# Full-height last products, one set of statistics for two normalisations, and one order of the two streams per engine

## The diff under test

There are three parts. The last product of every `up` and `qk` result uses all 128 rows: the stacked tail weights get their low part in rows 64 to 127 for every column block, and the moving operand is the low part of the duplicated tail. Each result is then five products of one shape, one after the other, in one function (`weights_first`), and no product is issued ahead for the next result. In the second attention layer the step `renorm` goes: one set of statistics of `r1` gives both factors, 1/sqrt(v + eps) for the kept value and 1/sqrt(v(1 + eps) + eps^2) for the twice normalised one, and `nx` is made from `r1` directly; the kept value is written in a later step, `keep`. Each of the four engines gets an interleaving string of its own.

```diff
--- before.py
+++ after.py
@@ -37,7 +37,7 @@
     steps = []
     for L in range(2):
         steps += [("gather", L, 0)] if L == 0 else []
-        steps += [("stats", L, 0)] + ([("renorm", L, 0)] if L else []) + [("norm", L, 0), ("turn", L, 0)]
+        steps += [("stats", L, 0), ("norm", L, 0), ("turn", L, 0)] + ([("keep", L, 0)] if L else [])
         steps += [("qk", L, i) for i in range(3)] + [("v", L, i) for i in range(2)]
         steps += [("peak", L, t) for t in range(T + 1)]
         for t in range(T + 1):
@@ -63,16 +63,11 @@
 FFN = ffn_steps()
 
 
-def merged_order():
-
-    order = ORDER
-    n_a, n_f = order.count("A"), order.count("F")
-    order += "A" * (len(ATT) - n_a) + "F" * (len(FFN) - n_f)
-    assert order.count("A") == len(ATT) and order.count("F") == len(FFN)
-    return order
-
-
-ORDER = "AFFFFFAFFFAFAFFAFAAAAFAFFFFFAFFAFAFFAAFAFFAAFAAFFAFAFFAFFAFFAAFAFFAFAFFAFAAAAAFAFFAFAFAFFAAFFFAFAAAAFAFAFAFFAFAFAFAFF"
+PE_ORDER = "FAFFFFFFAFAFAFAFAAAFFAFFFFAFFFAFAFFAFFAAFFAFFAAFAFAFAFFAFAFAFAAFFAFAAAFAAAFAAFAFAFFFAFAFFAAFFAFAAFAAFAFAFAFAFFFAAFFFA"
+ACT_ORDER = "FAFAFFFFFFFFAFAFAAFAFFAAFFFAFAFAFFFFAAAAFAAFFAFFFAFFAAFAFFAFFFAAAAAFAAFAAFAFAFFFFFAAAFAFAFAAAFFAFAAFAAAFFAAFFAFAFFFFF"
+DVE_ORDER = "FAFFFAFFFFAFAFFFAFAAFFAAFFAFAFAAAFFFFFAAAFFFAFAFFFFAAFFAAFAFFAAAFAAAFFAAFAAAFFAFAAFFFFAFFAAFAAFAFAFAFFAAFAFFAFAFAFAFF"
+POOL_ORDER = "AFFFFFAAAAFFFAFAAAFAFFFAAAFAFFAAFAFAAFAFAAFAFAFFAFAAFFAFAFAFAFFAFFFFFAFFAFAFFAAFFFFAAAAAFAFFFAAFFFFFAAFFAAAFAFFAFAFFF"
+assert all(o.count("A") == len(ATT) and o.count("F") == len(FFN) for o in (PE_ORDER, ACT_ORDER, DVE_ORDER, POOL_ORDER))
 
 
 def tower(nc, x_ids, W, qk_w, v_w, qk_b, v_b, out_w, out_b, ln1_g, ln1_b, mlp_w1, mlp_b1, mlp_w2, mlp_b2,
...
@@ -364,9 +359,8 @@
 
             return sum(32 if pieces[j][0] == "tail" else 16 for j in range(i % STAGES, i + 1, STAGES))
 
-        def drive(eng, attention, feed_forward):
-
-            order = merged_order()
+        def drive(eng, attention, feed_forward, order):
+
             for step in ATT:
                 attention(0, *step)
 
...
@@ -441,15 +435,29 @@
                             emb[:, t, :], None, W,
                             bass.IndirectOffsetOnAxis(ap=idx[:, t:t + 1], axis=0)).then_inc(emb_in, 16)
                 elif step == "stats":
+                    pool.wait_ge(stats_ready, count(stats_ready, g, L + 1))
                     if L == 0:
-                        rstd(g, stats_ready, a_mv, a_ve, ve_ready, a_rs, rstd_ready, 1, nx_ready, 0)
+                        if any_yet(x1_ready, g, 0):
+                            pool.wait_ge(x1_ready, count(x1_ready, g, 0))
+                        apart(pool, g)
+                        pool.tensor_scalar(a_ve[:, 0, :], a_mv[:, :, 1], EPS, None, ALU.add).then_inc(ve_ready, 1)
+                        pool.wait_ge(ve_ready, count(ve_ready, g, 1))
+                        pool.tensor_tensor(out=a_rs[:, 0, :], in0=a_ve[:, 0, :], in1=mhalf[:, 0, :],
+                                           op=ALU.pow).then_inc(rstd_ready, 1)
                     else:
-                        rstd(g, stats_ready, a_mv, a_ve, ve_ready, a_rs, rstd_ready, 2, nx_ready, 1)
-                elif step == "renorm":
-                    rstd(g, stats_ready, a_mv, a_ve, ve_ready, a_rs, rstd_ready, 3, x1_ready, 1)
+                        pool.wait_ge(nx_ready, count(nx_ready, g, 1))
+                        apart(pool, g)
+                        pool.tensor_scalar(a_ve[:, 0, :], a_mv[:, :, 1], EPS, None, ALU.add)
+                        pool.tensor_scalar(a_ve[:, 1, :], a_mv[:, :, 1], 1.0 + EPS, EPS * EPS, ALU.mult,
+                                           ALU.add).then_inc(ve_ready, 1)
+                        pool.wait_ge(ve_ready, count(ve_ready, g, 2))
+                        pool.tensor_tensor(out=a_rs[:, :, :], in0=a_ve[:, :, :], in1=mhalf[:, :, :],
+                                           op=ALU.pow).then_inc(rstd_ready, 1)
                 elif step == "v" and i == 0:
-                    pool.wait_ge(nx_ready, count(nx_ready, g, L + 1))
-                    if L == 0:
+                    if L == 1:
+                        pool.wait_ge(x1_ready, count(x1_ready, g, 1))
+                    else:
+                        pool.wait_ge(nx_ready, count(nx_ready, g, 1))
                         if any_yet(handoff, g, 0):
                             pool.wait_ge(handoff, count(handoff, g, 0))
                         if any_yet(f_tr, g, -2):
...
@@ -601,16 +609,8 @@
                 else:
                     dve.tensor_copy(w.tail[:, :], s[:, 0:w.cols]).then_inc(split_hi, 1)
                     dve.wait_ge(split_hi, i + 1)
-                    if w.cols % (2 * P):
-                        dve.tensor_tensor(out=w.tail[EB:P, :], in0=s[EB:P, 0:w.cols], in1=w.tail[EB:P, :].bitcast(F32),
-                                          op=ALU.subtract).then_inc(split_done, 1)
-                        continue
-                    raw_pairs = s[:, 0:w.cols].rearrange("p (c a n) -> p c a n", a=2, n=P)
-                    pairs = w.tail[:, :].rearrange("p (c a n) -> p c a n", a=2, n=P)
-                    dve.tensor_tensor(out=pairs[EB:P, :, 0, :], in0=raw_pairs[EB:P, :, 0, :],
-                                      in1=pairs[EB:P, :, 0, :].bitcast(F32), op=ALU.subtract)
-                    dve.tensor_tensor(out=pairs[0:EB, :, 1, :], in0=raw_pairs[0:EB, :, 1, :],
-                                      in1=pairs[0:EB, :, 1, :].bitcast(F32), op=ALU.subtract).then_inc(split_done, 1)
+                    dve.tensor_tensor(out=w.tail[EB:P, :], in0=s[EB:P, 0:w.cols], in1=w.tail[EB:P, :].bitcast(F32),
+                                      op=ALU.subtract).then_inc(split_done, 1)
 
 
             for half in range(2):
@@ -668,14 +668,12 @@
                 elif step == "stats":
                     dve.wait_ge(res_done, count(res_done, g, 2))
                     statistics(g, r1, a_bn, bn_ready, a_mv, stats_ready, 2)
-                elif step == "renorm":
-                    normalise(g, r0, r1, a_mv, a_rs, rstd_ready, 2, x1_ready)
-                    dve.wait_ge(x1_ready, count(x1_ready, g, 1))
-                    statistics(g, r0, a_bn, bn_ready, a_mv, stats_ready, 3)
+                elif step == "keep":
+                    normalise(g, r0, r1, a_mv, a_rs[:, 0, :], rstd_ready, 2, x1_ready)
                 elif step == "norm":
                     if any_yet(att_tr, g, 4 * L):
                         dve.wait_ge(att_tr, count(att_tr, g, 4 * L))
-                    normalise(g, nx, r0 if L else emb, a_mv, a_rs, rstd_ready, 1 if L == 0 else 3, nx_ready)
+                    normalise(g, nx, r1 if L else emb, a_mv, a_rs[:, L, :], rstd_ready, L + 1, nx_ready)
                 elif step == "turn" or step == "back":
                     n = 2 * (2 * L + (0 if step == "turn" else 1))
                     dve.wait_ge(att_hi, count(att_hi, g, n + 1))
...
@@ -863,30 +861,22 @@
                 mm.then_inc(folded, 1)
             pe.wait_ge(ready, 1)
 
-            def head_products(dst, w, c, x, start, hi=None, lo=None):
+            def weights_first(dst, w, c, x, parts=None):
 
                 cols = slice(c * P, (c + 1) * P)
-                if hi is not None:
-                    pe.wait_ge(*hi)
-                pe.matmul(dst, w.hi[:, cols], x[0][:, :], start=start, stop=False)
+                if parts:
+                    pe.wait_ge(*parts[0])
+                pe.matmul(dst, w.hi[:, cols], x[0][:, :], start=True, stop=False)
                 pe.matmul(dst, w.lo[:, cols], x[0][:, :], start=False, stop=False)
-                if lo is not None:
-                    pe.wait_ge(*lo)
-                return pe.matmul(dst, w.hi[:, cols], x[1][:, :], start=False, stop=False)
-
-            def high_tail(dst, w, c, x, stop):
-
-                return pe.matmul(dst, w.tail[:, c * P:(c + 1) * P], x[2][:, :], start=False, stop=stop)
-
-            def four_products(dst, w, c, x, start, stop):
-
-                head_products(dst, w, c, x, start)
-                return high_tail(dst, w, c, x, stop)
-
-            def low_tail(dst, w, c, x, start, stop):
-
-                half = slice(EB * (c % 2), EB * (c % 2) + EB)
-                return pe.matmul(dst, w.tail[half, c * P:(c + 1) * P], x[3][half, :], start=start, stop=stop)
+                if parts:
+                    pe.wait_ge(*parts[1])
+                pe.matmul(dst, w.hi[:, cols], x[1][:, :], start=False, stop=False)
+                if parts:
+                    pe.wait_ge(*parts[2])
+                pe.matmul(dst, w.tail[:, cols], x[2][:, :], start=False, stop=False)
+                if parts:
+                    pe.wait_ge(*parts[3])
+                return pe.matmul(dst, w.tail[:, cols], x[3][:, :], start=False, stop=True)
 
             def tokens_first(dst, x, t, w, c0, m, parts=None):
 
@@ -932,19 +922,10 @@
                         if any_yet(res_done, g, 2 * L):
                             pe.wait_ge(res_done, count(res_done, g, 2 * L))
```

(68 more changed lines are left out.)

## The program it belongs to

```python
h = take(W.T, x)                       # 0 for the pad id
h = h + attn(layernorm(h), w_qkv, b_qkv, w_out, b_out)
# FFN block, applied to y = layernorm(h); its result is added to h
y = layernorm(h)
x = y + attention(ln(y, ln1_g, ln1_b), in_w, in_b, out_w, out_b)
x = x + gelu(x @ mlp_w1 + mlp_b1) @ mlp_w2 + mlp_b2
xm = ln(x, ln2_g, ln2_b)
gates = softmax of the top 2 of 4 of (xm @ gate_w.T + gate_b)
x = x + sum_e gates[e] * (gelu(xm @ exp_w1[e] + exp_b1[e]) @ exp_w2[e] + exp_b2[e])
return h + x
```

## Baseline

| | before |
|---|---|
| time, median of 3 runs | 4581.19 us (4579.38 to 4582.93) |
| the profiled execution | 4581.38 us, span 4579.6 us |
| TensorE (PE) busy | 4315.4 us, 94% |
| weight loads (PEld) busy | 3475.1 us, 76% |
| VectorE (DVE) busy | 2122.3 us, 46% |
| ScalarE (ACT) busy | 1991.9 us, 43% |
| GpSimd (POOL) busy | 967.4 us, 21% |
| chain that ended last, by engine | PE 80%, DVE 8%, issue 8%, ACT 2%, POOL 1% |

### Profiler output for the unedited kernel

How to read it: one execution, slowest core, us unless ns; L and a number is a source line. 1 busy time by engine, 2 the same in 40 slices (tenths; PEclk the granted TensorE clock), 3 DMA queues, 4 the chain that set the end, 5 groups by cost and what they waited for, 6 DMA issues and landing times.

```text
span 4579.6 us, 98679 instructions
## 1 busy us (share of the span) xinstructions
PE 4315.4 (94%) x38260; PEld 3475.1 (76%) x38260; DVE 2122.3 (46%) x5107; ACT 1991.9 (43%) x2522; POOL 967.4 (21%) x887
## 2 busy tenths in 40 slices
PE   5799999999999999999999999999999999999998
PEld 4687777777777777777777777777777777777777
DVE  4444444444444444544444444444444445444441
ACT  1344444444444444444444444444444444444442
POOL 1211222211222121222121222112221212221211
PEclk9799999999999999999999999999999999999999
DMA  3000000000000000000000000000000000000000
GB/s 86 5 8 7 3 8 8 8 8 4 5 8 8 8 8 2 7 8 8 8 8 1 8 8 8 8 5 5 8 8 8 8 2 7 8 8 8 8 1 8
DMA packets 40357, 40.90 MB, mean 9 GB/s; under 512 B 12064, under 2 KB 36512, under 8 KB 39968
## 3 DMA queue, kind: packets, MB, share of 16 engines
q1 hardware_dynamic: 33824, 22.03, 1.7%
q0 software_dynamic: 6144, 12.59, 1.0%
HBM read 22.02 MB, written 12.58 MB: 8 GB/s over the span
## 4 chain that ended last, share of the span: by engine, by line
PE 80%; DVE 8%; issue 8%; ACT 2%; POOL 1%; SPq 0%; DMA 0%; DVEq 0%; ACTq 0%; POOLq 0%
PE db L1067 26%; PE u L871 6%; PE att L989 5%; PE u L875 5%; PE u L872 5%; PE u L879 5%; PE att L964 4%; PE ob L1001 4%; PE u L889 4%; DVE top L711 3%; PE ob L1007 2%; PE ob L975 2%; PE att L911 2%; PE att L917 1%; ACT prob L532 1%
## 5 line engine op out<-in xcount | busy, mean ns | idle before, releaser
L1067 PE MATMUL db<-w,hid 128*128 128x192 f32 x7680 | 1387.8, 331 | 36.7 <-DVE xf L769 29.5
L1067 PEld LDWEIGHTS db<-w,hid 128*128 128x128 f32 x7680 | 1239.5, 190 | 119.7 <-DVE xf L769 48.7
L557 ACT ACTIVATE hid<-u,b 128x512 f32<-128x512 f32 x960 | 660.5, 688 | 1413.4 <-PE u L889 775.8
L711 DVE TENSOR_REDUCE top<-att 128x12 f32<-128x1536 f32 x256 | 450.0, 1758 | 231.9 <-PE att L964 231.9
L776 DVE SCALAR_TENSOR_TENSOR xf<-db,comb,xf 128x192 f32<-128x192 f32 x512 | 213.9, 418 | 706.1 <-PE db L1067 701.7
L871 PE MATMUL u<-fa,w_hi 128*128 128x512 f32 x960 | 478.5, 498 | 63.7 <-issue 63.0
L532 ACT ACTIVATE prob<-att 128x1536 f32<-128x1536 f32 x256 | 371.9, 1453 | 246.8 <-PE att L989 245.7
L494 POOL TENSOR_TENSOR xf<-xf,eb 128x192 f32<-128x192 f32 x128 | 75.6, 591 | 1636.5 <-DVE xf L776 1636.5
L875 PE MATMUL u<-fa,w_hi 128*128 128x512 f32 x960 | 397.9, 415 | 0.1
L879 PE MATMUL u<-fa,w_tail 128*128 128x512 f32 x960 | 396.9, 413 | 0.0
L872 PE MATMUL u<-fa,w_lo 128*128 128x512 f32 x960 | 396.6, 413 | 0.0
(11 more groups left out here) (186 smaller groups left out, 6814.2 us busy)
## 6 DMA issues: line engine op xcount, KB each, us to landing
out<-xf SPq DMA_DIRECT2D x128, 96.0 KB, 1.6
w<-in_exp_w SPq DMA_DIRECT2D x4, 576.0 KB, 10.0
emb<-in_table,idx POOLq DMA_INDIRECT x128, 2.7
hid<-in_exp_w SPq DMA_DIRECT2D x4, 384.0 KB, 4.4
hid<-in_exp_w SPq DMA_DIRECT2D x8, 192.0 KB, 4.6
w<-in_mlp_w SPq DMA_DIRECT2D x1, 576.0 KB, 8.1
idx<-in_ids SPq DMA_DIRECT2D x32, 2.0 KB, 1.6
hid<-in_qk_w SPq DMA_DIRECT2D x2, 192.0 KB, 5.2
```

The lines of the kernel that those rows point to most:

```text
L557: act.activation(hid[:, b % 2, i, :], U[u % 2][:, :], ACT.Gelu, bias=b1[:, b, i:i + 1]).then_inc(gelu_done, 1)
L711: dve.tensor_reduce(top[:, i % 2, :, :].rearrange("p c (j r) -> p j c r", j=J)[:, :, :, D], A[:, :, 0:CW].rearrange("p j (c n) -> p j c n" ...
L1067: mm = pe.matmul(dst, hid[:, b % 2, m, tok], w2[b][:, m, :], start=(m == 0), stop=(m == MH - 1))
```

## Expected

TensorE was taken to set the pace, busy for 131.20 of 137 us in the steady loop. Savings of 82 + 25 + 4, 111 us off 4581, gave 4470 us, range 4405 to 4540.

## Measured

The edit cost 2.6% of the run time.

The changed kernel takes 4699.24 us (4694.97 to 4700.55) against 4582.06 us for the kernel before on the same chip: a ratio of 1.0258, interval 1.0243 to 1.0273. It is 117 us slower; 111 us quicker was forecast.

What follows compares the result with a forecast made beforehand.

Steps and rivals of the forecast that it cites:

- The step on the pairs of half products: Up-projections and q/k on TensorE: full products save 0.15 us per pair, 82 us, and 25 us at single half products.
- The step on the second normalisation: Second attention layer: dropping the second normalisation of the same data saves 4.4 us where the first group runs alone, nothing in the loop.
- the one on the strings: Steady loop: separate engine orders may shorten or lengthen TensorE's 5.8 us idle per 137; with a quicker TensorE, counted as nothing.
- The strongest counter-case: Steady loop: separate strings bring an engine too early, TensorE waits 5 us more per iteration, 150 us, giving 4620; slower 0.10.

## Looking back

### Why the prediction was wrong

**What was measured, and the main cause.** The kernel went from 4582 to 4699 us, 117 us slower, where 4470 us was predicted (range 4405 to 4540). The main cause is in GpSimd's new string: it puts the second layer's statistics ahead of three bias sums of the experts, so that GpSimd waits 33 us for the statistics with the sums undone, delivers the factor, and starts the sums at the very moment at which VectorE starts to normalise nx with it. The four VectorE instructions then take 1705 ns each instead of 376, and TensorE, which needs nx next, waits 221.9 us for it in all instead of 21.3. With the sums moved ahead of the statistics in the changed kernel it took 4483.69 us, 107.5 us less than before. With the sums moved behind the second factor in the kernel before, and nothing else changed, that took 4829.65 us, 238 us more. So the order alone costs some 225 us in the changed kernel (117 + 107.5, from two comparisons; the two medians taken directly are 216 us apart), and everything else in the change together saves 107.5.

**How the 225 us come about.** 170 us are TensorE's added wait, 221.9 less 51.9. The rest is, by an estimate, the clock behind the wait. After the stop of 6.59 us the clock is at its lower level, 1.2 of 2.4 GHz (granted 0.50); from the first transpose of nx to the third q/k product it took 4.76 us (2398.47 to 2403.23), and in the kernel with the sums moved, where the stop is 1.08 us and the clock stays at 1.00, it took 2.56 us (2425.64 to 2428.20). If every one of some 31 stops is followed by the same 2.2 us, that is 68 us. The two terms make 238 us, a little more than the 225 measured. The mean granted clock points the same way: 0.954 with the collision, 0.974 without. In the kernel before with the sums moved behind, 169 of the 238 us are added wait, which leaves 69.

**Does GpSimd really hold VectorE up, rather than its data coming late?** The semaphore wait is over before the instruction begins, and the duration itself is what grows. VectorE work that reads one input from PSUM, TensorE's output memory, is not stretched beside the same sums. In the changed kernel this addition runs while GpSimd's next sum instruction does (2399.93 to 2401.77), and takes 0.69 us as it does in the kernel with the sums moved, where GpSimd is idle beside it:

```profile
2400.26 0.69 DVE L684 TENSOR_TENSOR xa<-att,xa 128x512 fp32r<-128x512 f32 x1 [1.84 <-ACT xa L522]
```

The kernel before, whose sums lie elsewhere, shows the same (timeline, VectorE and GpSimd):

```profile
2300.56 1.86 POOL L489 TENSOR_TENSOR eb<-eb,n 128x768 f32<-128x768 f32 x1
2301.86 0.55 DVE L718 TENSOR_TENSOR q<-ob,q 128x384 f32<-128x384 f32 x1
```

The addition at L718 takes 0.55 us there, its mean over the kernel being 549 ns; one of its inputs lies in PSUM. The slow instruction has its one input and its output in SBUF. The Trainium skill, page "SBUF — State Buffer", section "Who interferes with whom", says that VectorE in a two-port mode (open to `tensor_scalar`) and GpSimd contend for a shared pair of SBUF ports, and that whichever issues first has the pair for its whole instruction while the other is fully blocked. The trace agrees: each 0.37 us instruction came through behind one GpSimd instruction of 1.47 or 1.80 us, and in the iteration read closely all four ended 0.12 us after theirs. No run tested the ports by themselves, or shows that this instruction used such a mode; that the overlap with the sums is the cause was tested in both directions.

**The step on the pairs of half products was right in kind and a fifth too large.** The prediction read the distances between starts, found 1.09 us around a pair against 0.92 us for full products, and took 107 us for all of them, 4470 us being built on it. With the full products alone the kernel took 4505.35 us, 86 us less than before (interval 76 to 95). TensorE waited 36 us more for VectorE in three waits, enough to cover the 21 us that are missing (11 to 31 by the interval): a slot saved in front of a wait is partly waited out. No run separates this from the size of the saving at each pair. A reading by the rows streamed, by which a full product costs twice a half one and the change some 100 us more, would have had the sign wrong.

**The step on the second normalisation.** The prediction took 4.4 us once for the dropped pass, where the first group runs alone, and nothing in the loop. In the trace it is 3.4 us there. The full products with one set of statistics and the old string took 4507.02 us, the full products alone 4505.35 us: no difference shows.

**The step that failed is the one on the strings.** The prediction put nothing for the separate orders and a quicker TensorE together. In its place the runs show +225 us for the one order of GpSimd, beside -23 us for the strings as such. The strongest counter-case of the prediction was that a separate string brings an engine to a step too early and TensorE waits 5 us more per iteration, which gave 4620 us, with a chance of 0.10 for slower. It had half of the mechanism. GpSimd did come to the statistics too early, but its own wait of 33 us is not what TensorE pays for: TensorE pays because the sums left over then run beside VectorE's normalisation and stretch it from 1.25 to 6.76 us. The counter-case has neither that nor the lower clock behind the stop, so it is partly luck that its 5 us come close to the 5.5 measured (6.59 against 1.08).

The step that should have been done was to write GpSimd's string out. It puts the second of the four sums right behind the slot of the second normalisation, and the two others behind it with nothing of GpSimd's between. In the kernel before, GpSimd is idle for 23 us ahead of its second statistics with all sums already over (timeline of GpSimd):

```profile
2332.45 0.23 POOL L426 TENSOR_SCALAR a_ve<-a_mv 128x4 f32<-128x4 f32 x1 [23.15 <-DVE a_mv L642]
```

That trace has no sum beside the normalisation of nx from which a price could have been read; that there would now be one, the string shows.

The four new strings, once the sums are moved, are worth 23 us: 4483.69 us with them, 4507.02 us with the old string on all four (ratios 0.9762, up to 0.9784, and 0.9816, from 0.98). With them TensorE waits 87 us less for four other results of VectorE and ScalarE, and 34 us more for nx and 16 us more for the other stream's normalised input, 37 us less in all. They also bring ScalarE 62 more loads of function tables at 1283 ns each (376 against 314); no run isolates what those cost.

**The sum, as the runs have it:** products -86 us, single statistics 0, new strings without the collision -23, collision +225: +116 us. That this meets the +117 measured confirms nothing: the 225 were worked out from the 117 themselves. What stands apart from it are the 238 us from added wait and clock, and the 238 us of the kernel before with nothing but its sums moved behind.

### What to carry to other kernels

When a change gives an engine a new order, write the order out and look at what that engine starts in the moment after it has released another one: bulk passes of GpSimd beside four short SBUF-to-SBUF VectorE instructions that TensorE waits for cost it 5.5 us each time here. Put such passes into idle time that the engine has anyway. Price a matmul by the distance between starts, not by its duration or its rows, and take off what the waits behind it will give back; a stop of TensorE can cost more than its length, as the one of 6.59 us here did with the slow stretch behind it.

### What the runs showed of the hardware that was not expected

- A VectorE `tensor_scalar` of 128x192 in float32, SBUF to SBUF, takes 376 ns alone and 1631 ns in the median (up to 1957) beside GpSimd `tensor_tensor` passes of 128x768. Those stay at 1.47 and 1.81 us in the mean, against 1.48 and 1.82 us without the overlap: in this overlap VectorE bears the whole cost. The tile view of nx in the changed kernel (shortest, median and longest, ns; four of the 128 run without sums):

```profile
L649 DVE TENSOR_SCALAR nx<-r,a_mv,a_rs x128: 375/1631/1957, 126.5 to 4536.5; 128x192 f32<-128x192 f32 x128
```

- Two half-height products in the two halves of TensorE's rows are not cheaper here than two full ones: 0.76 us from the product ahead to the product behind, against 0.69 us for three full slots, and one slot of 0.33 us behind them.
- A stop of 6.59 us left TensorE at the lower clock level for the next 5 us (granted clock 0.50 from 2398.40 to 2403.60), a stop of 1.08 us at the same place did not (1.00).
